# Routed experts in 17 groups of 512 rows and 21 groups of 256 rows instead of 31 groups of 512

## What was changed

The 31 groups of 512 rows become 17 groups of 512, which take only whole 512-row blocks of the experts' lists as far as there are any, and 21 groups of 256 for the rest. That is 14,080 rows where there were 15,872. The planning on VectorE places both kinds. The small groups have a program of their own, in which blocks of hidden columns go in pairs, so that ScalarE and VectorE still take 512 columns at a time, and in which ScalarE makes the high parts. In all units the down projection takes three matmuls of 256 columns in place of one of 512 and one of 256, so one PSUM half holds the sum; ScalarE alone weights the rows in place of ScalarE and VectorE together. The weight transfers have two semaphores, one for w12 and one for w3, and in a wide unit the first low split of the next weights is made after block 4 and not after block 5.

```diff
-GROUPS = EXPERTS - 1 + TOPK * TOK // CW
+GW = CW // 2
+GT = CT // 2
+WIDE = -(-(TOPK * TOK - EXPERTS * (CW - 1)) // CW)
+NARROW = (TOPK * TOK - WIDE * CW) // GW + EXPERTS - 1
+GROUPS = WIDE + NARROW
 def each_unit(eng, unit, small):
...
+            small(0, 1)
+            with eng.Fori(0, (NARROW - 3) // 2) as i:
+                small(2 * i + 1, 0)
+                small(2 * i + 2, 1)
+            small(NARROW - 2, 0)
+            small(NARROW - 1, 1)
+            unit(FIRST + GROUPS, 0, CHUNKS - 1)
 # sync: weight loads
 def load_weights(g, waits=True):
                 e = sp.value_load(group_at[0:1, bass.ds(g, 1), 1:2], min_val=0, max_val=EXPERTS)
+                if waits:
+                    wait_alone(sp, s["w12_split"], g)
+                sp.dma_start(raw_w12[:, :, :], e_w12[...]).then_inc(s["raw12_loaded"], 16)
+                if waits:
+                    wait_alone(sp, s["w3_split"], g)
+                sp.dma_start(raw_w3[:, :, :], e_w3[...]).then_inc(s["raw3_loaded"], 16)
 # scalar: a wide unit's end
-                    wait_alone(act, s["acc_used"], m + 1)
                     act.wait_ge(s["acc_ready"], m + 1)
                     for t in range(CT):
-                        ins = A(low_half[:, t, :], ps[:, 4 + t, D:2 * D], ACT.Copy, scale=group_w[...])
-                    ins.then_inc(s["low_ready"], 1)
+                        ins = A(e_rows[:, t, :], ps[:, 4 + t, 0:D], ACT.Copy, scale=group_w[...])
+                    ins.then_inc(s["acc_used"], 1)
 # scalar: a small unit
+            def small(b, u):
+                m, g, p = FIRST + WIDE + b, WIDE + b, 1 - u
...
+                act.wait_ge(s["acc_ready"], m)
+                split_hi(nxt, 1 - u, 0)
+                silu(0)
+                if not last:
+                    act.wait_ge(s["gT_ps"], nxt + 1)
+                    A(u_hi[...], ps[:, 4 + 2 * (1 - p), :]..., ACT.Copy).then_inc(s["gu_hi"], 1)
+                split_hi(nxt, 1 - u, 1)
+                high(0, 2)
+                silu(1)
+                high(2, 2)
+                silu(2)
+                high(4, 1)
+                high(5, 1)
+                split_hi(nxt, 1 - u, 2)
+                wait_alone(act, s["acc_added"], rows_done(g, True))
+                wait_alone(act, s["group_w_ready"], g + 1)
+                act.wait_ge(s["acc_ready"], m + 1)
+                for t in range(GT):
+                    ins = A(e_rows[:, t, :], ps[:, 4 + 2 * p + t, 0:D], ACT.Copy, scale=group_w[...])
+                ins.then_inc(s["acc_used"], 1)
 # vector: a small unit
+                if not first:
+                    split_lo(g, u, 2)
+                split_lo(nxt, 1 - u, 0)
+                gated(0)
+                if not last:
+                    dve.wait_ge(s["gu_hi"], nxt + 1)
+                    V.tensor_tensor(u_lo[...], ps[:, 4 + 2 * (1 - p), :]..., u_hi[...], ALU.subtract).then_inc(s["guT_ready"], 1)
+                split_lo(nxt, 1 - u, 1)
+                low(0, 2)
+                gated(1)
+                group_weights(g, True)
+                low(2, 2)
+                gated(2)
+                low(4, 1)
+                low(5, 1)
 # vector: planning
-                od.step(...)      # 13 steps, one kind of group
+                od.step(V.tensor_copy(cnt, ps[:, 4, 256:256 + EXPERTS]))
+                whole(wide, cnt, CW, False)
+                od.step(place(0, WIDE, wide, CW, None))
+                earlier(taken, wide)
+                od.step(V.tensor_scalar(taken, taken, -1.0, float(WIDE), ALU.mult, ALU.add))
+                od.step(V.tensor_scalar(taken, taken, 0.0, None, ALU.max))
+                od.step(V.tensor_tensor(taken, taken, wide, ALU.min))
+                od.step(V.scalar_tensor_tensor(rem, taken, -float(CW), cnt, ALU.mult, ALU.add))
+                whole(rem, rem, GW, True)
+                place(WIDE, NARROW, rem, GW, taken).then_inc(s["group_at_ready"], 1)
 # tensor: down projection of chunks and wide groups
-                        ins = M(ps[:, 4 + t, :], hid[0][:, k, tt], hi_lo, start=k == 0, stop=k == HK - 1)
+                        M(o, hid[0][:, k, tt], w_lo, start=k == 0, stop=False)
+                        ins = M(o, hid[0][:, k, tt], w_hi, start=False, stop=k == HK - 1)
                         if k < HK - 1:
-                            M(ps[:, 4 + t, 0:D], hid[1][:, k, tt], w["w3"][:, k, 0, :], start=False, stop=False)
+                            M(o, hid[1][:, k, tt], w_hi, start=False, stop=False)
 # tensor: a small unit
+                wait_alone(pe, s["w12_split"], g + 1)
+                wait_alone(pe, s["guT_ready"], g + 1)
+                for j in range(HK // 2):
+                    n, x = m * HK + 2 * j, (p + j) % 2
+                    pe.wait_ge(s["pair_free"], n + 2 if known(b, 0) and j == 0 else n)
+                    for k in (2 * j, 2 * j + 1):
+                        for v in range(2 if k < HK - 1 else 1):
+                            for d in range(KD):
+                                ins = mm3(ps[:, 2 * x + v, o], w["w12"][0][:, d, a], w["w12"][1][:, d, a],
+                                          u_hi[:, d, cols], u_lo[:, d, cols], d == 0, d == KD - 1)
+                    ins.then_inc(s["h12_ready"], 2)
+                    if j == 0:
+                        pe.wait_ge(s["acc_used"], m + 1)
+                        if not last:
+                            wait_alone(pe, s["gathered"], rows_done(nxt + 1, True))
+                            ...   # 4 transposes of the next rows
+                            ins.then_inc(s["gT_ps"], 1)
+                wait_alone(pe, s["w3_split"], g + 1)
+                for k in range(HK):
+                    ...   # waits for hid_ready: pairs (0,1), (2,3), then 4, then 5
+                    for t in range(GT):
+                        M(o, hid[0][:, k, tt], w_lo, start=k == 0, stop=False)
+                        ins = M(o, hid[0][:, k, tt], w_hi, start=False, stop=k == HK - 1)
+                        if k < HK - 1:
+                            M(o, hid[1][:, k, tt], w_hi, start=False, stop=False)
+                ins.then_inc(s["acc_ready"], 1)
```

More of the change, by code:

```diff
@@ L376, in tower, with each_unit @@
         PIECES = KD + 1
-        def each_unit(eng, unit):
+        def each_unit(eng, unit, small):
             unit(0, 1, 0, first=True)
@@ L385, in each_unit, with known, rows_done, group_cols @@
             unit(FIRST, 0, 0, g=0, nxt=1)
-            with eng.Fori(0, (GROUPS - 3) // 2) as i:
+            with eng.Fori(0, (WIDE - 3) // 2) as i:
                 unit(FIRST + 2 * i + 1, 1, 1, g=2 * i + 1, nxt=2 * i + 2)
                 unit(FIRST + 2 * i + 2, 0, 0, g=2 * i + 2, nxt=2 * i + 3)
-            unit(FIRST + GROUPS - 2, 1, 1, g=GROUPS - 2, nxt=GROUPS - 1)
-            unit(FIRST + GROUPS - 1, 0, 0, g=GROUPS - 1, nxt=GROUPS)
-            unit(FIRST + GROUPS, 1, CHUNKS - 1)
+            unit(FIRST + WIDE - 2, 1, 1, g=WIDE - 2, nxt=WIDE - 1)
+            unit(FIRST + WIDE - 1, 0, 0, g=WIDE - 1, nxt=WIDE)
+            small(0, 1)
[5 more added lines that the diff above has]
+            unit(FIRST + GROUPS, 0, CHUNKS - 1)
+        def known(g, value):
+            return isinstance(g, int) and g == value
+        def rows_done(g, narrow=False):
+            return 16 * (CT * WIDE + GT * (g - WIDE)) if narrow else 16 * CT * g
+        def group_cols(g, narrow=False):
+            return (WIDE * CT + (g - WIDE) * GT, GT) if narrow else (g * CT, CT)
         def acc_rows(c):
@@ L469, in _ @@
             sp.wait_ge(s["group_at_ready"], 1)
-            load_weights(0)
+            load_weights(0, False)
             store_shared(0)
@@ L485, in _ @@
                 store_shared(c)
-            sp.wait_ge(s["w_split"], 1)
             load_weights(1)
             store_shared(FIRST - 1)
-            with sp.Fori(2, GROUPS - AHEAD + 2) as g:
-                wait_alone(sp, s["w_split"], g)
-                load_weights(g)
[L492 to L497, removed]
+            for first, last, narrow in ((2, WIDE - AHEAD + 2, False), (WIDE - AHEAD + 2, GROUPS - AHEAD + 2, True)):
+                with sp.Fori(first, last) as g:
+                    load_weights(g)
+                    wait_alone(sp, s["tabs_loaded"], 16 * (g + AHEAD - 2))
+                    load_table(g + AHEAD - 2, narrow)
+            for g in range(GROUPS - AHEAD + 2, GROUPS + 1):
+                load_weights(g)
+            sp.wait_ge(s["acc_added"], rows_done(GROUPS, True))
             sp.wait_ge(s["acc_started"], 16)
@@ L635, in add_rows @@
                 else:
-                    pool.wait_ge(s["acc_added"], 16 * CT * g)
-                for t in range(CT):
-                    n = g * CT + t
+                    pool.wait_ge(s["acc_added"], rows_done(g, g >= WIDE))
+                for t in range(nt):
+                    n = c0 + t
                     nc.gpsimd.indirect_dma_start(acc, bass.IndirectOffsetOnAxis(ap=scatter_ids[:, n:n + 1], axis=0),
@@ L877, in unit, with silu, high @@
```

(120 more changed lines are left out.)

130 lines of the change are left out of this document (78 added, 52 removed).

## What the kernel has to compute

```python
E, K = (8, 4)
H = D * 2 * 4 // 3            # 682
def _swiglu(u, w1, w2, w3):
    h = jnp.einsum('...d,hd->...h', u, w1)
    v = jnp.einsum('...d,hd->...h', u, w2)
    return jnp.einsum('...h,dh->...d', jax.nn.sigmoid(h) * h * v, w3)
gate = jnp.einsum('bsd,ed->bse', x, Wg) + routing_bias
_, top_idx = jax.lax.top_k(gate, K)
mask = jax.nn.one_hot(top_idx, E, dtype=gate.dtype).sum(-2)
masked_gate = jnp.where(mask > 0, gate, -jnp.inf)
weights = jax.nn.softmax(masked_gate, axis=-1) * mask
out = _swiglu(x, Ws1, Ws2, Ws3)
h1 = jnp.einsum('bsd,ehd->ebsh', x, W1)
h2 = jnp.einsum('bsd,ehd->ebsh', x, W2)
eo = jnp.einsum('ebsh,edh->ebsd', jax.nn.sigmoid(h1) * h1 * h2, W3)
out = out + jnp.einsum('ebsd,bse->bsd', eo, weights)
```

## Baseline

| | before |
|---|---|
| Time, median of 3 | 1786.94 us (1783.3 to 1787.55) |
| Profiled execution, its time / span | 1787.48 us / 1785.2 us |
| TensorE matmuls busy | 1559.3 us (87%), 6,854 |
| VectorE busy | 1239.5 us (69%) |
| ScalarE busy | 620.9 us (35%) |
| GpSimd busy | 530.3 us (30%) |
| 1200 to 1400 us, in the routed experts: matmuls / VectorE / ScalarE / GpSimd busy | 196.25 / 149.80 / 79.47 / 90.43 us |
| the same 200 us: granted clock, share of the DMA engines, GB/s | 1.00, 0.50, 133 |
| Matmuls of line 329: idle before them, of it released by the weight split of VectorE (w, L1324) | 16.1 us, 13.5 us |
| VectorE: product, 128x512 (L1357) / low part, 128x512 (L1361) | 685 ns / 695 ns |
| VectorE: split of w3, 128x1536 (L1324) | 1752 ns |

### Its profile

How to read it: one execution, slowest core, us unless ns; L and a number is a source line. 1 busy time by engine, 2 the same in 40 slices (tenths; PEclk the granted TensorE clock), 3 DMA queues, 4 the chain that set the end, 5 groups by cost and what they waited for, 6 DMA issues and landing times.

```text
span 1785.2 us, 21293 instructions
## 1 busy us (share of the span) xinstructions
PE 1559.3 (87%) x6854; PEld 1140.5 (64%) x6854; DVE 1239.5 (69%) x2347; ACT 620.9 (35%) x891; POOL 530.3 (30%) x498
## 2 busy tenths in 40 slices
PE   5779998768696877865799999999999999999998
PEld 4643443335463545554688888887888788887787
DVE  5554774677778787773566777777777777777776
ACT  2213546232323333231212333343343433434332
POOL 1001212000101011016573334454445544455432
PEclk8856998878797979877899999999999999999999
DMA  3310001000000000000201444455544554455544
GB/s 113 124 37 0 0 0 51 0 1 1 12 1 12 0 12 10 3 13 5 79 30 52 141 139 120 121 149 138 142 113 128 149 137 141 109 134 147 137 128 104
DMA packets 53231, 130.79 MB, mean 73 GB/s; under 512 B 18626, under 2 KB 36930, under 8 KB 48628
## 3 DMA queue, kind: packets, MB, share of 16 engines
q1 hardware_dynamic: 26308, 96.94, 14.8%
q0 software_dynamic: 26880, 33.31, 11.3%
HBM read 104.76 MB, written 28.08 MB: 74 GB/s over the span
## 4 chain that ended last, share of the span: by engine, by line
PE 53%; DVE 27%; issue 13%; ACT 4%; POOL 2%; DVEq 1%; POOLq 0%; ACTq 0%
PE ps L329 8%; PE ps L331 8%; PE ps L330 8%; DVE w_lo L1324 6%; PE ps L1579 5%; PE ps L1501 4%; PE ps L1541 4%; DVE prod_t L1357 4%; PE ps L1393 3%; PE ps L1465 3%; DVE w L1324 3%; PE ps L1556 3%; DVE hid_hi L1359 2%; PE ps L1451 2%; DVE u_lo L1370 2%
## 5 line engine op out<-in xcount | busy, mean ns | idle before, releaser
L329 PE MATMUL ps<-u_hi,w_hi 128*128 128x512 f32 (+1 forms) x814 | 328.2, 403 | 16.1 <-DVE w L1324 13.5
L639 POOL DMA_INDIRECT acc<-e_rows,scatter_ids x124 | 210.8, 1700 | 395.2 <-DVE e_rows L1344 366.8
L330 PE MATMUL ps<-u_lo,w_hi 128*128 128x512 f32 (+1 forms) x814 | 322.4, 396 | 0.0
L331 PE MATMUL ps<-u_hi,w_lo 128*128 128x512 f32 (+1 forms) x814 | 322.2, 396 | 0.0
L1722 PE MATMUL ps<-w,hid_hi 128*128 128x512 f32 x888 | 298.3, 392 | 0.0
L855 ACT ACTIVATE act_t<-ps 128x512 f32<-128x512 f32 x222 | 132.2, 595 | 372.7 <-PE ps L331 372.7
L1357 DVE TENSOR_TENSOR prod_t<-act_t,ps 128x512 f32<-128x512 f32 x222 | 152.0, 685 | 135.8 <-ACT act_t L855 134.7
L1724 PE MATMUL ps<-w,hid_lo 128*128 128x256 f32 x740 | 208.1, 281 | 0.0
L329 PEld LDWEIGHTS ps<-u_hi,w_hi 128*128 128x128 f32 x814 | 153.5, 189 | 64.1 <-issue 26.6
L1722 PEld LDWEIGHTS ps<-w,hid_hi 128*128 128x128 f32 x888 | 163.9, 187 | 36.1
L331 PEld LDWEIGHTS ps<-u_hi,w_lo 128*128 128x128 f32 x814 | 153.3, 188 | 36.8
(11 more groups left out here) (259 smaller groups left out, 2272.5 us busy)
## 6 DMA issues: line engine op xcount, KB each, us to landing
raw_w<-e_w SPq DMA_DIRECT2D x32, 1416.0 KB, 6.0
raw_w<-e_w SPq DMA_DIRECT2D x32, 768.0 KB, 7.5
xT<-x_cols SPq DMA_DIRECT2D x6, 512.0 KB, 5.6
h<-x_rows SPq DMA_DIRECT2D x6, 512.0 KB, 6.3
u_dram<-x SPq DMA_DIRECT2D x6, 512.0 KB, 2.6
acc<-h SPq DMA_DIRECT2D x6, 512.0 KB, 2.7
out<-acc SPq DMA_DIRECT2D x5, 512.0 KB, 7.5
x_rows_g<-u_dram,gather_ids POOLq DMA_INDIRECT x124, 2.8
```

Of the source, the lines that this page charges most:

```text
L329: nc.tensor.matmul(outp, st_hi, mv_hi, start=start, stop=False)
L330: nc.tensor.matmul(outp, st_hi, mv_lo, start=False, stop=False)
L331: return nc.tensor.matmul(outp, st_lo, mv_hi, start=False, stop=stop)
L639: nc.gpsimd.indirect_dma_start(acc, bass.IndirectOffsetOnAxis(ap=scatter_ids[:, n:n + 1], axis=0), e_rows[:, t, :], None, compute_op=ALU.a ...
```

## Forecast, written ahead of the run

TensorE, busy 196.25 of 200 us, was taken to set the routed experts' time. Groups fall from 770 to 686 us, 84 less; planning adds 4, the last scatter saves 2: 1787 - 82 = 1705 us, 8 times in 10 between 1690 and 1730.

## Timing with the edit

The edit saved 3.9% of the run time.

| | before | after |
|---|---|---|
| Time, median | 1786.22 us (4 runs, 1783.3 to 1787.55) | 1717.25 us (4 runs, 1715.63 to 1718.8) |
| Span of the profiled execution | 1785.2 us | 1716.9 us |
| Matmuls | 6,854, 1559.3 us busy | 7,938, 1490.0 us busy |
| VectorE / ScalarE / GpSimd busy | 1239.5 / 620.9 / 530.3 us | 1159.6 / 670.7 / 549.7 us |

The ratio of after to before is 0.9612, 95% interval 0.96 to 0.9624: 69 us less.

What follows compares the result with a forecast made beforehand.

Steps and rivals of the forecast that it cites:

- TensorE's time goes with the columns, not with the number of weight loads: Routed experts' matmuls: 512 columns follow after 0.23 us, 256 after 0.12 us, although each has its own weight load.
- The strongest rival: 256-column matmuls go at 0.19 us per load: narrow group 18.9 us, down projections 4.8 more, kernel about 1930; no own chance.
- A narrow group takes 13.0 us, 12.1 of TensorE and 0.9 of stalls: Groups of 256 rows: matmuls 11.7 us, transposes 0.4, stalls 0.9 for the barely covered silu-to-low-part chain; 21 such groups.
- A wide group falls from 24.84 to 24.3 us: Groups of 512 rows, 17 of them: earlier split and weighting moved to ScalarE shorten each to 24.3 us.
- the 0.5 us wait: In each 512-row group before the change: about 0.5 us of 24.84 is TensorE waiting for VectorE's weight split.
- The wide groups' down projection keeps its 7.9 us: Down projection of 512-row groups: 256 + 256 + 256 columns replace 512 + 256 and still take 7.9 us.
- Planning costs 4 us: Group planning in the first unit: about 20 more dependent VectorE steps on the path, plus 4 us.
- The last scatter saves 2 us: End of the kernel: the last scatter is shorter, minus 2 us.

## Review

### Why the prediction was right

**The main cause.** The kernel is 69 us faster because 14 of 31 groups of 512 rows became 21 groups of 256, and a group of 256 rows costs 12.62 us where one of 512 costs 24.86: 83 us less in the groups, of which 14 were given back around them. With every part of the change but the regrouping and its planning the kernel took 1787.85 us against 1788.41 us (ratio 1.0, 0.999 to 1.001), so the other parts together won no time. The forecast was 1705 us, between 1690 and 1730; the kernel took 1717.25.

**TensorE's time goes with the columns, not with the number of weight loads: held for 512 and 256 columns.** Matmuls of 256 columns in an unbroken row start about 0.12 us apart and those of 512 columns 0.23, each behind its own weight load. With the down projection as it was in shared and wide units (512 + 256 columns; 24 fewer matmuls and loads a unit, the product high x low left out of the sum) and no wait in the way, a wide group took 0.2 us less. The strongest rival, a pace of 0.19 us per recorded load and 1930 us in all, is ruled out; its own terms, 21 x 5.9 and 23 x 4.8 us on 1705, add to 1939 us. The page "TensorE: Matmul & The Clock Gate" of the Trainium skill, section "LDWEIGHTS (loading the stationary operand)", puts a load at its columns divided by 1.2 GHz, an estimate of 107 ns for 128. The 0.12 us between starts leaves room for such a load; the record's 0.19 us is longer, and no run shows how much of it is loading. The rule does not hold for fewer columns here: the 128-column transposes, which are no products of this kind, start 0.11 us apart (eight are recorded with 1.03 us, four with 0.60), hardly closer than the matmuls of 256.

**A narrow group takes 13.0 us, 12.1 of TensorE and 0.9 of stalls: right in kind, the stalls oversized.** It takes 12.62 us. The 66 matmuls of the hidden halves and the transposes took 8.2 us, the down projection 4.4 to 4.6, of it 0.3 to 0.5 us of waits for low parts, so TensorE's own work was 12.3 us. TensorE was 99% busy over the narrow groups although VectorE was at 79% and ScalarE at 71%. That is 8 us less than forecast over 21 groups.

**A wide group falls from 24.84 to 24.3 us: this step failed.** It stayed at 24.85, 9.5 us missed over 17 groups. I took the earlier split and the weighting moved to ScalarE for an end of the 0.5 us wait. But TensorE began a group only when all three splits were done, and VectorE did the same work from the fourth block to the last split; the next group began 11.86 us after the start of that work, and 11.85 before the change. Another order of the same work moves nothing if the last piece is still waited for. The weighting had stood where VectorE was idle anyway: the first product of a group came 3.79 us after the group's first matmul with it, 3.71 without. With the down projection put back to 512 + 256 columns the step stayed at 24.85 too. With TensorE's wait for w3 alone moved, from the start of the group to just ahead of the down projection, the step fell to 24.38 us and the kernel took 1708.87 us (ratio 0.9554); with both, 24.18 and 1705.52 us. The semaphore that the change had split in two was the means, and in wide groups both halves were still awaited at one place.

**The wide groups' down projection keeps its 7.9 us: slightly too low.** In three pieces it took 8.14 us, where it was 7.87.

**Planning costs 4 us: the right place, too small.** The first groups began 9.3 us later. VectorE planned for 10.5 us, against 4.1 before: 42 instructions where there were 16, 37 of them in a dependent row where there were 11 (not 13 and 35). So it was 26 more at 0.25 us each, where I had counted 20 at 0.2. TensorE's pause grew from 2.12 to 8.22 us, and after it the granted clock was 0.54 over 6 us, the lower of the two levels, 1.2 GHz, for most of them. Six matmuls of 512 and twelve of 256 columns took 5.3 us there, and at 0.233 and 0.12 us they would take 2.8: 2.5 us more. The page "TensorE: Matmul & The Clock Gate" of the Trainium skill, section "What's actually happening", says that TensorE drops to half rate when it has been idle; these windows agree. The three pieces in the shared units ahead of the groups make about 1.1 us of the rest: in two kernels that differ in the pieces alone, 91.06 and 90.01 us passed from the end of that pause to the first group's transposes. With most of the planning moved behind the first unit's last block the long pause and the low clock were gone, the first group began 10.0 us earlier and the kernel took 1708.04 us (ratio 0.9556, against 0.9612 for the change).

**Not in the sum: the meeting of the two kinds of groups.** The second step between narrow groups' transposes took 17.32 us in place of 12.62, 4.7 us lost. Four scatters of the last wide group, weight load and gather now meet in a group of half the length; how the loss divides over them is not shown. With the gather put ahead of the scatters the kernel took 1720.41 us, no gain: ScalarE then waited 4.51 us for the scatters in place of 1.79, and this step and the two behind it lost 7.2 us in place of 4.7.

**The last scatter saves 2 us: 1.2 seen, and lost again.** From the first matmul of the last unit to the end of the span it took 28.25 us, against 29.48 before. Ahead of that unit TensorE now waited 1.56 us, where the kernel before shows 0.46; its program waits there for VectorE's last split of w3, which ended at 1688.55 us, 0.1 us before the first matmul. And the later narrow steps had a mean of 12.66 us and not 12.62. What made the end shorter was not tested.

The misses sum to +9.5 (wide), -8 (narrow), +5.3 (start), +4.7 (meeting) and +2.7 (end and the rest), 14 us. Forecast was a gain of 82 us and measured one of 69, 13 less. That the two misses in the groups nearly cancel is luck: with narrow groups of 13.0 us the kernel would have taken about 1725 us, near the end of the range.

### What to carry to other kernels

Where TensorE is at 98% and its step goes with the columns, padded rows are the thing to cut, even if each smaller group loads and splits the same weights again: look whether the other engines and the DMA fit in the shorter step (here 0.75 and 71 to 79% of it). Before counting a wait as saved, follow it round the loop: an earlier start of one piece wins nothing if the last piece of the same engine's work is awaited at the same place; move the wait to where the data is read. A longer serial piece ahead of the loop is to be priced with TensorE's pause and, where the granted clock falls, with the slower matmuls that follow (here 6.1 and 2.5 us).

### What the runs showed of the hardware that I had not expected

- The wait of 0.35 us between two wide groups was in the record as "issue", with 0.19 us, and looked like a fixed cost of the loop; with the semaphore met in time it was gone altogether, the next group's first matmul followed after 0.11 us, and the step was 0.47 us shorter. This wait, barely too late, cost more than the profile's row of it.
- The recorded 0.19 us of a weight load overlaps the next load's record: in unbroken rows loads start every 0.12 us, and in the narrow groups 1,642 loads, 312 us if laid end to end, lie in 200 us beside the matmuls.
- A pause of 8.22 us was followed by about 6 us in which the granted clock was 0.54; a pause of 2.12 us at the same place in the kernel before was followed by windows at 1.00, but one of 2.48 us, in the kernel with everything but the regrouping, by a clock of 0.78 and 0.79 in the 4 us around its end and the 4 us after. What decides between them no run here shows.
